# Epsilon and the router's scores computed on GpSimd instead of VectorE in an attention and expert layer

**Trace summary.** How to read it: one execution, slowest core, us unless ns; L and a number is a source line. 1 busy time by engine, 2 the same in 40 slices (tenths; PEclk the granted TensorE clock), 3 DMA queues, 4 the chain that set the end, 5 groups by cost and what they waited for, 6 DMA issues and landing times.

```text
span 481.4 us, 21958 instructions
## 1 busy us (share of the span) xinstructions
PE 440.9 (92%) x7770; PEld 329.0 (68%) x7771; DVE 404.7 (84%) x1412; ACT 284.0 (59%) x823; POOL 338.9 (70%) x476
## 2 busy tenths in 40 slices
PE   3799999999999999999999998978999999999980
PEld 2456656566656666566666565657999999999980
DVE  5499999999999999999999999854778867777771
ACT  3566656766666675667666665525556555556640
POOL 2444577787777877887877788665768877766773
PEclk9999999999999999999999999979999999999996
DMA  7624333433353344334333433258878998888810
GB/s 208 188 63 99 70 85 81 113 83 85 81 117 80 90 88 105 89 81 102 97 85 85 112 79 75 53 139 246 241 227 248 271 259 237 234 239 237 233 40 0
DMA packets 85522, 64.36 MB, mean 134 GB/s; under 512 B 41558, under 2 KB 73112, under 8 KB 85428
## 3 DMA queue, kind: packets, MB, share of 16 engines
q1 hardware_dynamic: 68788, 28.46, 25.2%
q10 hardware_dynamic: 12288, 26.05, 19.9%
q0 software_dynamic: 4352, 8.60, 5.0%
HBM read 49.18 MB, written 14.34 MB: 132 GB/s over the span
## 4 chain that ended last, share of the span: by engine, by line
PE 62%; ACT 13%; issue 6%; DVE 5%; DMA 5%; POOL 4%; SPq 2%; ACTq 1%; POOLq 0%; DVEq 0%
PE T L500 14%; PE S L490 13%; ACT k_own L939 9%; PE T L415 8%; PE S L405 5%; PE M L373 5%; PE M L429 5%; ACT prob_t L930 3%; PE M L464 2%; PE M L463 2%; PE M L460 2%; PE S L393 2%; DMA k_rows<-v_own 2%; PE M L437 2%; PE M L480 2%
## 5 line engine op out<-in xcount | busy, mean ns | idle before, releaser
L964 ACT ACTIVATE hidT<-S,w_tile 128x128 f32<-128x128 f32 x284 | 81.2, 369 | 56.1 <-PE S L490 53.5
L939 ACT ACTIVATE k_own<-k_pad,cf_sb 128x256 f32<-128x256 f32 x256 | 108.7, 503 | 2.5 <-POOL k_pad L1050 2.4
L930 ACT ACTIVATE prob_t<-T 128x512 f32<-128x512 f32 x128 | 69.6, 595 | 51.3 <-PE T L415 51.2
L1147 POOL DMA_INDIRECT out<-done_rows,token_i x71 | 71.7, 1010 | 19.3 <-issue 14.8
L1077 POOL DMA_INDIRECT routed_rows<-row,place_i x64 | 68.9, 1076 | 15.8 <-issue 11.8
L590 DVE TENSOR_REDUCE neg_max<-S 128x16 f32<-128x1024 f32 x64 | 77.6, 1212 | 2.8 <-PE S L405 2.8
L500 PE MATMUL T<-w_sb,hidT 128*128 x568 | 77.0, 278 | 3.0 <-ACT hidT L964 1.8
L596 DVE TENSOR_TENSOR below_max<-S,neg_max 128x1024 f32<-128x1024 f32 x64 | 77.8, 1215 | 0.1
L490 PE MATMUL S<-rowsT,w_tile 128*128 128x128 f32 x568 | 76.7, 278 | 0.0
L500 PEld LDWEIGHTS T<-w_sb,hidT 128*128 128x128 f32 x568 | 69.1, 192 | 5.0 <-issue 4.4
L405 PE MATMUL S<-k_own,qT 64*32 64x512 f32 x1024 | 70.4, 607 | 0.0
(11 more groups left out here) (129 smaller groups left out, 705.3 us busy)
## 6 DMA issues: line engine op xcount, KB each, us to landing
w_tile<-w_with_b ACTq DMA_DIRECT2D x71, 322.0 KB, 3.9
v_own<-k_rows SPq DMA_DIRECT2D x128, 72.0 KB, 2.5
rows_in<-routed_rows SPq DMA_DIRECT2D x71, 66.0 KB
k_rows<-v_rows SPq DMA_DIRECT2D x32, 144.0 KB, 2.9
xT<-x_turned SPq DMA_DIRECT2D x32, 128.0 KB, 3.1
x_in<-in_x SPq DMA_DIRECT2D x32, 128.0 KB, 3.4
out<-done_rows,token_i POOLq DMA_INDIRECT x71, 3.9
routed_rows<-row,place_i POOLq DMA_INDIRECT x64, 2.8
```

The lines of the kernel that those rows point to most:

```text
L930: act.activation(prob_t[:, u % 2, 4 * half:4 * half + 4].rearrange("p n q -> p (n q)"), T[:, half], ACT.Exp, scale=SCALE).then_inc(prob_re ...
L939: ins = act.activation(k_own[:, b % 2, h, SEG:], k_pad[:, b % 2, SEG:], ACT.Identity, scale=cfs("own8")[:, h:h + 1])
L964: ins = act.activation(hidT[:, j % 2, c * P:(c + 1) * P], S[:, j % 2, c * P:(c + 1) * P], ACT.Gelu, bias=w1_tile[:, j % W1_RING, FF + c:FF ...
L1147: nc.gpsimd.indirect_dma_start(out=out_rows, out_offset=bass.IndirectOffsetOnAxis(ap=token_i[:, j:j + 1], axis=0), in_=done_rows[:, j], in ...
```

**Starting point.**

- time, median of 3 runs: 482.56 us (482.49 to 482.76)
- the profiled execution: 483.46 us, span 481.4 us
- busy share of the span: PE 92%, DVE 84%, ACT 59%, POOL 70%
- busy in 160 to 210 us (50 us): PE 47.95, DVE 48.73, ACT 33.12, POOL 38.26 us
- chain that ended last: PE 62%, ACT 13%, issue 6%, DVE 5%, DMA 5%, POOL 4%

**Task.**

```python
x = layernorm(x + attention(x))            # (x - mean) / sqrt(var + 1e-5)
scores = einsum('bsh,he->bse', x, wr) + br
expert_id = argmax(scores, axis=-1)
h = gelu(einsum('bsh,ehf->ebsf', x, w1) + b1)
y = einsum('ebsf,efh->ebsh', h, w2) + b2
x = layernorm(x + y of the chosen expert)
```

**Change tried.** The addition of epsilon to the variance (L630) moves from VectorE to GpSimd, directly in front of the root, in all 64 units. The multiplication of the router's columns and the addition of the bias (L641, L646) move to GpSimd for the first 15 groups, one unit earlier in the program; the last group stays on VectorE.

```diff
-            def add_eps(u):
-                dve.wait_ge(mv_ready, u + 1)
-                dve.tensor_scalar(veps[:, u % 4], mean_var[:, u % 4, 1:2], EPS, None, ALU.add).then_inc(veps_ready, 1)
...
                 elif t == 2:
                     deviation(last)
-                    add_eps(last)
...
                 shift(k)
-                if g2 is not None:
-                    scale_score(g2)
...
                     add_residual(k - 1)
-                if g2 is not None:
-                    add_score(g2)
...
                     find_top(g2)
-                if k >= 1:
-                    add_eps(k - 1)
...
             def normalise(u):
+                pool.wait_ge(mv_ready, u + 1)
+                nc.gpsimd.tensor_scalar(veps[:, u % 4], mean_var[:, u % 4, 1:2], 1.0, EPS, ALU.mult, ALU.add).then_inc(veps_ready, 1)
                 pool.wait_ge(veps_ready, u + 1)
...
+            def weigh(g):
+                units = slice(4 * (g % 2), 4 * (g % 2) + 4)
+                pool.wait_ge(rstd_ready, 4 * g + 4)
+                nc.gpsimd.tensor_tensor(scaled[:, :, :], resid[:, units, P:OUT], rstd[:, units].to_broadcast([P, 4, 8]),
+                                        ALU.mult).then_inc(scaled_ready, 1)
+                pool.wait_ge(scaled_ready, g + 1)
+                if g >= 1:
+                    pool.wait_ge(at_top_ready, g)
+                nc.gpsimd.tensor_tensor(score[:, :, :], scaled[:, :, :], br_sb[:, :].unsqueeze(1).to_broadcast([P, 4, 8]),
+                                        ALU.add).then_inc(score_ready, 1)
...
+                if k >= 5 and k % 4 == 1:
+                    weigh((k - 5) // 4)
                 if k >= 1:
                     normalise(k - 1)
```

**Outcome.** Change in run time: +0.41%.

The changed kernel takes 484.10 us (median of 20 runs, 482.26 to 486.07) against 482.49 us for the kernel before in the same session (20 runs). The ratio, taken over the runs and not as the quotient of the two medians (1.0033), is 1.0041, 95% interval 1.0027 to 1.0055: it is slower by 0.41%, about 2.0 us. Now and then an execution of a kernel falls into a slower state of the chip; the ratios and times of the experiments are those of the other executions. The profiled execution took 484.10 us, its span is 482.3 us.

What follows compares the result with a forecast made beforehand. The prediction took TensorE's queue, with ScalarE's copies, to set the attention stage's pace, VectorE running ahead. Of 14.9 us taken from VectorE about 0.6 us would reach the end, GpSimd's some 20 us hardly any: 482.0 us, range 479.3 to 483.8.

Steps and rivals of the forecast that it cites:

- a gain of 0.6 us: Attention stage: about 0.6 us in total reaches the end, from a few units in which VectorE is the late one.
- that GpSimd had room: GpSimd, attention stage: some 20 us of new work fits, as it waited 44.2 us for epsilon before its roots.
- That VectorE runs ahead of need: Attention stage: TensorE's queue with ScalarE's copies sets the pace; VectorE's divide ends 0.23 us before the transpose starts.
- the 14.9 us that the prediction counted as VectorE's relief: VectorE: 64 epsilon additions of 147 ns and 15 pairs of router operations of 183 ns each leave it.
- The rival: GpSimd's sums for the next keys delay ScalarE's spreading; an eighth of 20 us gives 485.0 us; slower overall had 0.20.
- The sizes of GpSimd's new operations: GpSimd: 64 operations of about 0.19 us and 30 of 32 columns at 0.25 us, some 20 us.
- the relief of VectorE turns into wait: Attention stage: most of VectorE's 14.9 us becomes wait before the reciprocal, where it already waits 5.1 us for TensorE.

**Why the prediction was wrong.**

The prediction was 482.0 us, most likely a gain of 0.6 us, with 483.8 us as the upper bound; measured were 484.1 us.

**Main cause.** The work that GpSimd got delays its large sums, and two small operations of VectorE then wait behind them; that costs more than the work that VectorE lost is worth. Given to GpSimd for units 0 to 55 with VectorE's work left in place, the added work made the kernel 0.92% slower (0.65 to 1.19), about 4.4 us; with VectorE relieved for those units it was 0.38% (0.18 to 0.58), so the relief gave back about 0.54%. (In the first of these GpSimd still waits for VectorE's epsilon as well, so that the price of the load alone may be somewhat high.) The whole change measured 0.41%.

The cost falls in the group units, one in four, in which VectorE finds the experts of four units by comparisons of 32 columns. Such a unit took 4.13 us plus the lengths of its first two comparisons in the kernel before, and 4.05 us plus their lengths in the changed one: the relief is worth 0.08 us there. The two comparisons took 5.95 us in the 13 group units up to unit 54 of the kernel before, 7.29 us in the changed kernel, and 11.92 us with the load alone, where these units were 6.03 us longer in the profiled execution and the other units up to 56 were unchanged. GpSimd comes later to its two sums for the next batch (0.73 us each), and a comparison that meets such a sum does not finish while it runs: one that takes 0.16 us alone took 0.72 us with the load alone, and ended 0.06 us after the sum.

The Trainium skill, "SBUF — State Buffer", section "SBUF: two separate sides", says that VectorE and GpSimd take a shared pair of ports by an exclusive lock, among others where a VectorE operation has two inputs in SBUF and GpSimd's reads SBUF, and that the loser "fully blocks". For the sums the trace agrees: the two comparisons have two SBUF inputs, and where they met a sum they ended 0.05 to 0.06 us after it, while a reduction with one input kept its 0.17 us beside a sum, also where it began during it. For the power of one column it does not: the last comparison has two SBUF inputs as well, and in the kernel before it kept its 0.15 us in all 13 group units although GpSimd's power (0.57 us) ran from before its start to after its end.

**The step that failed: that GpSimd had room.** In its sum the prediction set GpSimd's some 20 us of new work at nothing, because GpSimd "waited 44.2 us" in front of its roots. That was right as a sum and wrong as a price. With the scores alone moved, this wait (for VectorE's epsilon, or for the variance once the epsilon is GpSimd's) between 60 and 285 us fell from 28.3 to 22.7 us and the time rose by 0.05% (not resolved); with epsilon alone to 11.9 us and 0.22%; with both to 6.9 us and 0.41%. What counts is where GpSimd's sums then lie, and the wait is no measure of that by itself: with epsilon alone the first comparison met a sum in only 3 of 13 group units. In the kernel before, it already met one in 12, but mostly only its end (0.19 us in the median), and the second met none; in the changed kernel the first took 0.32 us in the median, and the second met a sum in two units, at 0.60 us each; with the load alone it was 0.63 us, and five units.

**That VectorE runs ahead of need.** Right for the unit that was read, where the divide ended 0.23 us before the transpose that uses it; wrong for the group units, where the transpose starts 0.06 us after the divide. There VectorE sets the pace, there the moved score operations lay, and there most of the relief was lost: two score operations fewer, 0.36 us by their rows, brought VectorE only 0.08 us sooner to its first comparison, measured from the transpose that begins the unit. One of them had run while the next operation waited for the one before: with it between them the statistics began 0.31 us after the residual, without it 0.33. The epsilon had cost nothing there: the second comparison began 0.03 us after the first ended, with the epsilon between them and without. So the 14.9 us that the prediction counted as VectorE's relief, a sum of row lengths, were 5.0 us of its busy time, and 0.8 us of the 13 group units.

**The rival.** The way to be slower was named as GpSimd's sums coming late, but for ScalarE's copy of the keys, at 485.0 us. The late sums are what happened; ScalarE is not who paid: between 20 and 285 us it waited 0.1 us in front of those copies, before and after. VectorE's comparisons paid.

**What was right.** The sizes of GpSimd's new operations (0.19 and 0.25 us, as estimated; its busy time rose by 19.1 us) and that in three units of four the relief of VectorE turns into wait: the wait in front of its reciprocal rose from 5.8 to 9.4 us.

**What stays open.** The profiled executions of the two kernels differ by 0.38 us over units 0 to 56, less than the mean loss, for the comparisons' lengths vary from execution to execution: two executions with the old program up to unit 55 took 59.61 and 58.85 us for the 13 group units, two with the new one 60.13 and 61.10. By these four the loss there is 1.4 us of the 2.0, an estimate. How much the end of the stage adds, where GpSimd's last needed send came 2.59 us later, isn't settled: the change made there alone measured 0.14% (-0.12 to 0.41). The profiled pair cannot tell. TensorE ran at half its clock (1.2 GHz) for 6.8 us from 318.4 us on in the kernel before, and for 3.4 us from 329.6 us on, among the first expert tiles, in the changed one, each time behind a stretch in which it was less busy (85% from 285 us on before, 81% after, against 96% in 160 to 210 us); the last transpose came 1.55 us earlier in the changed kernel and the expert tiles took 1.25 us longer. Over all executions the granted clock was nearly the same: 0.983 in the mean of the changed kernel's 20, 0.984 with the load alone, 0.984 in 69 executions of the kernel before. Nor is it settled where epsilon alone lost its 0.22%, as its profile shows group units of 4.49 us.

**What to carry to other kernels.**

Before work moves from VectorE to GpSimd, ask which of VectorE's operations with two SBUF inputs GpSimd's operations will then lie on: a small one can take as long as the large GpSimd operation that it meets. Idle time of GpSimd in front of a wait is not room by itself, so price the load by itself, with the relief left out, in one run. Count the relief by the engine's busy time, not by the sum of its rows, for short operations overlap. And where units are of several kinds, read the slack in each kind: one unit in four set this result.

**What the runs showed of the hardware.**

A VectorE comparison of 128 x 32 with two inputs in SBUF takes 0.16 to 0.19 us alone. Where it met a GpSimd sum of 128 x 256 it ended 0.05 to 0.06 us after that sum, and took up to 0.80 us (with the load alone). A VectorE reduction with one input kept its 0.17 us beside such a sum, and a comparison kept its 0.15 us beside GpSimd's power of one column. A GpSimd addition took 190 ns on one column, 251 ns on 32 and 0.73 us on 256; the power of one column took 567 ns.
